# Value products of four heads at once, cross scores in quarters around the context transposes, keys ahead of queries, 14 and 6 warming products

## The chip, the cores and the metric

The kernel runs on the 8 cores of one Trainium2 chip. Each core takes two of the sixteen sequences and all weights; no core waits for another. A core has five engines with instruction streams of their own: TensorE (PE: matrix products and transposes into PSUM), VectorE (DVE), ScalarE (ACT), GpSimd (POOL) and SyncE (SP, which issues transfers). They wait for each other by semaphores, and each takes its stream in order. The metric is the device time of one launch in microseconds, which the slowest of the eight cores sets. Dies are cores 0 to 3 and cores 4 to 7.

## The reference

Two transformer layers on x of 16 sequences x 128 tokens x 256. The change touches the first two of six steps: causal self-attention with 16 heads of 16 (L_A), and cross-attention to a context of 128 keys at three levels of detail (L_X: the keys, their means over two and over four).

```python
# step 1 (self-attention), x = x + attn(layernorm(x))
scores = einsum('bhqd,bhkd->bhqk', q, k) * rel_emb[clip(|i-j|, 0, 16)]
scores = where(causal, -inf, scores)
ctx = einsum('bhqk,bhkd->bqhd', softmax(scores / sqrt(hd)), v)
out = ctx @ Wo + bo
# step 2 (cross-attention), x = x + gated(layernorm(x)); mha: 16 heads, softmax over the keys
acc = mha(query, k, v)
for _ in range(2):              # 64, then 32 keys
    k, v = downsample(k), downsample(v)
    acc = acc + mha(query, k, v)
hier = acc / 3
# steps 3 to 6: mixture of experts, gated linear attention, cross-attention with one head, linear
```

## The kernel before

Each engine has a function with its whole instruction list written out by hand, as calls of small helpers; the order of those calls is the order on the engine. T = 2 sequences (t = 0, 1) go through the stages alternately.

Start: GpSimd zeroes an operand, `keep_warm(16, ...)` runs sixteen 128-column products of it whose results nobody reads (L946), then `ln_T` (L953) transposes the normalized x of both sequences as soon as VectorE has it (`ln_xn`, L1500), `keep_warm(4, ...)` runs four more, and `a_q(0)`, `a_k(0)`, `a_k(1)` (L939) follow when ScalarE has copied the transposed x (`copy_T`, L576).

Self-attention: `a_scores(t)` (L985, L990), `a_lowest` on VectorE (L1522), the exponentials on ScalarE, `a_turn(t, g)` (L999: four heads' probabilities transposed into PSUM), `a_pTs` (ACT, L609: copied to SBUF), `a_av(t, g)` (L1008: for each head of group g one product of its transposed probabilities, 128x128, with its values, 128x17: sixteen values and a column of ones for the sum). `a_norm(t)` on VectorE (L1533, L1535) divides, `a_ctx_T(t)` (L1015) transposes, `a_ctxT` (ACT, L613) copies, `a_out(t)` (L939) is the output product, `a_add(t)` (L1541) adds it to x. For t = 1 the layer norm of step 2 follows from there: L1481, L1483, L1485 on VectorE, L412 on GpSimd, L1500, then `ln_T(L_X,1)`, `copy_T(L_X,1)`, `x_q(1)`.

Cross-attention goes by quarters n = 4t + q of four heads. `x_scores(t, c)` (L1087) makes the scores of the two quarters 2c and 2c + 1: one 512-column product on rows 0 to 63 of the array, one on rows 64 to 127. For each quarter VectorE takes sums and maxima (`x_max`: L1589, L1590; `x_max_low`: L1596, L1598) and the negated bias (`x_negate`, L1606), GpSimd shifts the lower levels (L458, L476), ScalarE exponentiates (`x_exp`, L637; `x_exp_low`, L647), PE transposes in two parts (`x_turn(t, q, 0)`: 4 transposes, `(t, q, 1)`: 3; L1106), ScalarE copies them (`x_pTs`, L655), and `x_av` (L1126) multiplies with the values: 17, 17, 34 and 68 columns, or 17, 17, 34. `x_turn` number m waits for copy m - 2, since two PSUM banks alternate. `x_scores(1,0)` waits for `x_exp(0,2)`, `x_scores(1,1)` for `x_exp(1,0)`.

The order of PE's calls between `x_v_low` (means of the values, L1050) and the middle of the cross-attention, before:

```python
x_v_low(); ln_T(L_X,0); x_q(0); a_av(1,0); a_turn(1,3); x_scores(0,0)
a_av(1,1); a_av(1,2); a_av(1,3); a_ctx_T(1); a_out(1)
x_turn(0,0,0); x_scores(0,1); x_turn(0,0,1); ln_T(L_X,1); x_turn(0,1,0)
x_av(0,0,0); x_q(1); x_turn(0,1,1); x_av(0,0,1); x_scores(1,0)
x_turn(0,2,0); x_av(0,1,0); x_turn(0,2,1); x_av(0,1,1); x_turn(0,3,0)
x_av(0,2,0); x_turn(0,3,1); x_scores(1,1); ...
```

Of the kernel before, what the change touches and what calls it, by code (L numbers as in the profile page):

```python
# [29 lines left out]
VW = HD + 1  # L30
NE = 16
# [62 lines left out]
def build(nc, A, out):  # L94
    with ExitStack() as ctx:
# [229 lines left out]
        def own(t):  # L325
            return 4 * t
# [243 lines left out]
        def _(act):  # L570
# [125 lines left out]
            copy_T(L_A,0)  # L696
            a_queries(0)
            copy_T(L_A,1)
# [36 lines left out]
            x_q(1)
# [200 lines left out]
        def _(pe):  # L936
# [65 lines left out]
            def a_av(t, g):  # L1002
                if g == 0:
                    pe.wait_ge(S["a_v"], t + 1)
                    pe.wait_ge(S["filled"], 3)
                pe.wait_ge(S["a_pT"], t * 4 + g + 1)
                for h in range(4 * g, 4 * g + 4):
                    m = pe.matmul(PS[:, own(t), h * VW:(h + 1) * VW], pT[:, g, (h % 4) * P:(h % 4 + 1) * P], va[:, t, h, :],  # L1008
                                  start=True, stop=True)
# [64 lines left out]
            def x_scores(t, c):  # L1074

                n = t * NQ + 2 * c
                pe.wait_ge(S["x_q"], t + 1)
                pe.wait_ge(S["km"], t * DC + c + 1)
                if n == 0:
                    pe.wait_ge(S["x_vl"], 1)  # L1080
                else:
                    pe.wait_ge(S["x_exp"], n - 1)
                if n == 2:
                    pe.wait_ge(S["a_pT"], 4 + 4)
                for half in range(2):
                    lanes = slice(half * P // 2, (half + 1) * P // 2)
                    pe.matmul(PS[:, S_BANK[(n + half) % 3], :], xq[lanes, t, c, :],  # L1087
                              km[lanes, t, c].rearrange("p h k -> p (h k)"), start=True, stop=True)\
                        .then_inc(S["x_s_ps"], 1)
# [53 lines left out]
            keep_warm(16, 0, xq[:, 0, 0, :])  # L1143
# [332 lines left out]
        def _(dv):  # L1476
# [188 lines left out]
            x_max(0,0)  # L1665
# [433 lines left out]
```

## Time and profile before

| | us |
|---|---|
| median of 3 runs | 171.85 (170.7 to 172.57) |
| the profiled execution | 173.22 |
| span of its slowest core (5) | 171.3 |
| spans of its cores 0 to 7 | 169.1, 169.3, 169.9, 169.0, 170.0, 171.3, 169.9, 168.4 |
| PE busy, share of the span | 162.0, 95% |
| DVE, ACT, POOL busy | 114.5, 94.2, 81.8 |
| chain that ended last, share of PE | 86% |

### The profile page before, as it was taken

How to read it: one execution, taken by the hardware profiler on the slowest of the kernel's cores; microseconds unless marked ns; L12 is line 12 of the kernel's file. 1: busy time of each engine (PE TensorE's matmuls, PEld its weight loads, DVE VectorE, ACT ScalarE, POOL GpSimd, SP SyncE). 2: the span in 40 equal slices, each digit the busy share in tenths (PEclk: the TensorE clock that was granted, in tenths of full speed). 3: DMA queues.
4: the chain of work that ended last, by engine and by line, in shares of the span. 5: the costliest groups of instructions: out<-in, count | busy, mean ns of one | idle time of the engine just before them, and what ended most of it. 6: DMA issues, size and time to landing. Idle time of an engine off the chain costs nothing.

```text
span 171.3 us, 3360 instructions; the slowest of 8 cores (168.4 to 171.3 us)
## 1 busy us (share of the span) xinstructions
PE 162.0 (95%) x1134; PEld 142.4 (83%) x1134; DVE 114.5 (67%) x349; ACT 94.2 (55%) x243; POOL 81.8 (48%) x116
## 2 busy tenths in 40 slices
PE   7999999997999999989999999999998999999873
PEld 7987898866588799869999899999995868898652
DVE  3537470848587795542798588888787479757671
ACT  2013594253589977237954677777541658263320
POOL 4305500394346471515966889999902013024541
PEclk9999987998589999999999999999999999999999
DMA  4999999999600087000000000000000000000001
GB/s 132 194 290 299 328 332 328 321 317 337 218 36 2 4 230 278 4 0 0 0 4 0 2 0 4 0 0 4 2 0 0 2 4 0 0 0 0 4 0 61
DMA packets 4240, 16.00 MB, mean 93 GB/s; under 512 B 1120, under 2 KB 1536, under 8 KB 3200
## 3 DMA queue, kind: packets, MB, share of 16 engines
q1 hardware_dynamic: 3936, 15.72, 29.3%
q8 instruction: 9, 0.15, 0.3%
q10 hardware_dynamic: 288, 0.07, 0.2%
q14 instruction: 7, 0.06, 0.1%
HBM read 15.53 MB, written 0.26 MB: 92 GB/s over the span
## 4 chain that ended last, share of the span: by engine, by line
PE 86%; DVE 6%; ACT 3%; issue 2%; POOL 1%; DVEq 0%; POOLq 0%; ACTq 0%
PE PS L939 20%; PE PS L1247 18%; PE PS L1126 7%; PE PS L1275 6%; PE PS L946 4%; PE PS L1008 4%; PE PS L1106 4%; PE PS L1262 4%; PE PS L1087 3%; PE PS L999 2%; PE PS L953 2%; PE PS L1354 2%; ACT on_chip_xnT L576 1%; PE PS L990 1%; PE PS L1363 1%
## 5 line engine op out<-in xcount | busy, mean ns | idle before, releaser
L1247 PE MATMUL PS<-on_chip_halves 128*128 128x256 f32 x258 | 35.3, 287 | 0.0
L1247 PEld LDWEIGHTS PS<-on_chip_halves 128*128 128x128 f32 x258 | 32.7, 192 | 0.6 <-issue 0.3
L483 POOL TENSOR_TENSOR on_chip_halves<-on_chip_e_gu,on_chip_halves 128x512 fp32r<-128x512 f32 x16 | 21.9, 1371 | 4.9 <-ACT on_chip_halves L680 3.8
L412 POOL TENSOR_TENSOR on_chip_ln_rs<-on_chip_ln_varsb,on_chip_mhalf 128x1 f32<-128x1 f32 x12 | 6.7, 556 | 28.5 <-DVE on_chip_ln_varsb L1485 27.4
L576 ACT ACTIVATE on_chip_xnT<-PS 128x256 f32<-128x256 f32 x12 | 4.6, 384 | 20.3 <-PE PS L953 17.3
L1795 DVE SCALAR_TENSOR_TENSOR on_chip_X<-PS,on_chip_comb_sb,on_chip_X 128x256 f32<-128x256 f32 x34 | 15.0, 477 | 0.5 <-PE PS L1262 0.2
L1783 DVE TENSOR_TENSOR on_chip_work<-PS,on_chip_work 128x256 f32<-128x256 f32 (+1 forms) x22 | 9.3, 422 | 7.9 <-ACT on_chip_work L780 7.9
L1275 PE MATMUL PS<-on_chip_halves 128*128 128x256 f32 x90 | 13.1, 283 | 0.0
L780 ACT ACTIVATE on_chip_work<-PS 128x256 f32<-128x256 f32 (+1 forms) x22 | 8.4, 383 | 7.9 <-PE PS L1247 6.3
L1275 PEld LDWEIGHTS PS<-on_chip_halves 128*128 128x128 f32 x90 | 11.8, 192 | 0.0
L488 POOL TENSOR_TENSOR on_chip_halves<-on_chip_e_dn,on_chip_halves 128x256 fp32r<-128x256 f32 x15 | 11.1, 741 | 0.5 <-ACT on_chip_halves L689 0.5
L483 POOL TENSOR_TENSOR on_chip_halves<-on_chip_s_gu,on_chip_halves 128x512 fp32r<-128x512 f32 (+1 forms) x6 | 7.6, 1285 | 7.6 <-ACT on_chip_halves L680 7.6
L637 ACT ACTIVATE on_chip_work<-PS,on_chip_x_bias_sb 128x128 f32<-128x128 f32 x32 | 9.2, 382 | 3.2 <-DVE on_chip_x_bias_sb L1606 3.2
L1787 DVE TENSOR_TENSOR on_chip_halves<-on_chip_work,on_chip_halves 128x256 fp32r<-128x256 f32 x15 | 10.0, 668 | 0.5 <-ACT on_chip_halves L786 0.5
L655 ACT ACTIVATE on_chip_work<-PS 128x512 f32<-128x512 f32 (+1 forms) x16 | 8.5, 561 | 2.9 <-PE PS L1106 2.9
L1106 PEld LDWEIGHTS PS<-on_chip_const,on_chip_work 128*128 128x128 f32 x56 | 7.1, 158 | 3.4 <-issue 3.2
L680 ACT ACTIVATE on_chip_halves<-on_chip_e_gu 128x512 fp32r<-128x512 f32 x16 | 9.9, 619 | 0.0
L476 POOL TENSOR_TENSOR on_chip_work<-on_chip_work,on_chip_mx 128x256 f32<-128x256 f32 (+1 forms) x16 | 7.8, 512 | 3.7 <-DVE on_chip_mx L1596 3.7
L1522 DVE CUSTOM_DVE_ANT_0 on_chip_work<-PS,on_chip_nA 128x128 f32<-128x128 f32 x32 | 7.2, 288 | 3.5 <-PE PS L990 3.5
L1106 PE MATMUL PS<-on_chip_const,on_chip_work 128*128 128x128 f32 x56 | 9.2, 292 | 0.0
L946 PE MATMUL PS<-on_chip_xq 128*128 128x128 f32 x40 | 7.8, 381 | 1.0 <-POOL on_chip_mhalf L425 1.0
L689 ACT ACTIVATE on_chip_halves<-on_chip_e_dn 128x256 fp32r<-128x256 f32 x15 | 6.3, 418 | 4.4 <-PE PS L1275 4.4
(210 smaller groups left out, 388.1 us busy)
## 6 DMA issues: line engine op xcount, KB each, us to landing
on_chip_e_gu<-e_gu SPq DMA_DIRECT2D x4, 1024.0 KB, 26.0
on_chip_e_dn<-e_dn SPq DMA_DIRECT2D x4, 512.0 KB, 28.9
on_chip_s_gu<-s_gu SPq DMA_DIRECT2D x1, 1408.0 KB, 18.1
on_chip_aw<-aw SPq DMA_DIRECT2D x2, 512.0 KB, 7.3
on_chip_xw<-xw SPq DMA_DIRECT2D x1, 1024.0 KB, 12.1
on_chip_mw<-mw SPq DMA_DIRECT2D x1, 1024.0 KB, 15.5
on_chip_late<-l_vg SPq DMA_DIRECT2D x1, 1024.0 KB, 7.9
on_chip_s_dn<-s_dn SPq DMA_DIRECT2D x1, 768.0 KB, 20.6
```

The costliest lines, as they stand in the source:

```text
L483: gp.tensor_tensor(half_of(wgu_low[b % NW], b), gate_up_of(b), half_of(wgu_high[b % NW].bitcast(F32), b), ALU.subtract).then_inc(S["w_low" ...
L488: gp.tensor_tensor(wdn_low[:, e % NDN], e_dn[:, e, :], wdn_high.bitcast(F32)[:, e % NDN], ALU.subtract)\
L680: act.activation(half_of(wgu_high[b % NW], b), gate_up_of(b), ACT.Copy).then_inc(S["w_high"], 1)
L939: m = pe.matmul(ps, lhsT(c), rhs(c), start=(c == 0), stop=(c == chunks - 1))
L946: pe.matmul(PS[:, bank, 0:P], operand, operand, start=True, stop=True)
L1106: k = pe.transpose(PS[:, bank, i * P:(i + 1) * P], probs, ident)
L1126: k = pe.matmul(PS[:, bank, o:o + VW * max(1, 2 * level)], pT2[:, m % 4, i * P:(i + 1) * P], values, start=True, stop=True)
L1247: m = pe.matmul(ps, half_of(w[b % NW], b)[:, g, c, :], x[:, c, :, :].rearrange("p t k -> p (t k)"), start=(i == 0), stop=(i == len(steps) ...
L1275: m = pe.matmul(down_sum(b, t), h[:, b % NW, t * P:(t + 1) * P], w[:, e % NDN], start=(i == 0), stop=(i == len(halves) - 1))
L1783: dv.tensor_tensor(hh[0:n, b % NH, :], ups, sg[up, b % NU, :], ALU.mult).then_inc(S["hh"], 1)
L1787: dv.tensor_tensor(hh_low[:, b % NW, :], hh[:, b % NH, :], hh_high.bitcast(F32)[:, b % NW, :], ALU.subtract).then_inc(S["hh_low"], 1)
L1795: return dv.scalar_tensor_tensor(out=X[:, t], in0=ps, scalar=comb[:, t, w:w + 1], in1=X[:, t], op0=ALU.mult, op1=ALU.add)
```

## The change

- `a_av`: the product of head h takes the values of heads h to h + 3 as its moving operand (68 columns, `AV_HEADS = 4`; at the last heads 51, 34, 17). Only its first 17 result columns stay, since the next head's product writes over the others.
- Start: 14 warming products ahead of the first transposes and 6 behind them, and `a_k(0)` ahead of `a_q(0)`; on ScalarE `copy_T(L_A,1)` ahead of `a_queries(0)`.
- `x_score(t, q)` makes one quarter's scores, and waits for `x_exp` of quarter n - 3; `x_scores` is two calls of it. Quarter 2 stands between `a_av(1,3)` and `a_ctx_T(1)`, quarter 3 between `a_ctx_T(1)` and `a_out(1)`.
- `a_av(1,0)` and `a_turn(1,3)` stand around `ln_T(L_X,0)`, `a_av(1,1)` ahead of `x_scores(0,0)`; two more warming products stand ahead of `x_av(0,0,0)`; `x_av` (0,0,0), (0,0,1) and (0,1,0) stand one place earlier each.
- ScalarE and VectorE: `x_exp(0,1)`, the copies and `x_negate` are put in an order to match.

```diff
             def a_av(t, g):
...
                 for h in range(4 * g, 4 * g + 4):
-                    m = pe.matmul(PS[:, own(t), h * VW:(h + 1) * VW], pT[:, g, (h % 4) * P:(h % 4 + 1) * P], va[:, t, h, :],
-                                  start=True, stop=True)
+                    n = min(AV_HEADS, H0 - h)
+                    m = pe.matmul(PS[:, own(t), h * VW:(h + n) * VW], pT[:, g, (h % 4) * P:(h % 4 + 1) * P],
+                                  va[:, t, h:h + n, :].rearrange("p h d -> p (h d)"), start=True, stop=True)
...
-            def x_scores(t, c):
-
-                n = t * NQ + 2 * c
+            def x_score(t, q):
+
+                n, c, half = t * NQ + q, q // 2, q % 2
                 pe.wait_ge(S["x_q"], t + 1)
                 pe.wait_ge(S["km"], t * DC + c + 1)
-                if n == 0:
-                    pe.wait_ge(S["x_vl"], 1)
-                else:
-                    pe.wait_ge(S["x_exp"], n - 1)
+                pe.wait_ge(S["x_vl"], 1)
                 if n == 2:
                     pe.wait_ge(S["a_pT"], 4 + 4)
...
+                if n > 2:
+                    pe.wait_ge(S["x_exp"], n - 2)
+                lanes = slice(half * P // 2, (half + 1) * P // 2)
+                pe.matmul(PS[:, S_BANK[n % 3], :], xq[lanes, t, c, :], km[lanes, t, c].rearrange("p h k -> p (h k)"),
+                          start=True, stop=True).then_inc(S["x_s_ps"], 1)
...
-            keep_warm(16, 0, xq[:, 0, 0, :])
+            keep_warm(14, 0, xq[:, 0, 0, :])
...
-            keep_warm(4, 0, xq[:, 0, 0, :])
+            keep_warm(6, 0, xq[:, 0, 0, :])
+            a_k(0)
             a_q(0)
-            a_k(0)
             a_k(1)
...
             x_v_low()
+            a_av(1,0)
             ln_T(L_X,0)
+            a_turn(1,3)
             x_q(0)
-            a_av(1,0)
-            a_turn(1,3)
+            a_av(1,1)
             x_scores(0,0)
-            a_av(1,1)
             a_av(1,2)
             a_av(1,3)
+            x_score(0,2)
             a_ctx_T(1)
+            x_score(0,3)
             a_out(1)
             x_turn(0,0,0)
-            x_scores(0,1)
             x_turn(0,0,1)
+            keep_warm(2)
+            x_av(0,0,0)
             ln_T(L_X,1)
             x_turn(0,1,0)
-            x_av(0,0,0)
+            x_av(0,0,1)
             x_q(1)
             x_turn(0,1,1)
-            x_av(0,0,1)
+            x_av(0,1,0)
             x_scores(1,0)
             x_turn(0,2,0)
-            x_av(0,1,0)
```

The first place is PE's stream from the first `ln_T` of step 2 to `a_out(1)` and the transposes behind it. Names are as in the kernel (`va` the values, `late` the keys by head, `cx` the context, `vx` and `vlow` the cross values). Before:

```order
L953 MATMUL PS<-on_chip_const,on_chip_xn 128x128 x2
L939 MATMUL PS<-on_chip_xnT,on_chip_xw 128x128 x4
L1008 MATMUL PS<-on_chip_va,on_chip_work 128x17 x4
L999 MATMUL PS<-on_chip_const,on_chip_work 128x128 x4
L1087 MATMUL PS<-on_chip_late,on_chip_xq 128x512 x2
L1008 MATMUL PS<-on_chip_va,on_chip_work 128x17 x12
L1015 MATMUL PS<-on_chip_const,on_chip_cx 128x128 x2
L939 MATMUL PS<-on_chip_aw,on_chip_cxT 128x256 x2
L1106 MATMUL PS<-on_chip_const,on_chip_work 128x128 x4
L1087 MATMUL PS<-on_chip_late,on_chip_xq 128x512 x2
```

And of the change, from the value products that now come first:

```order
L954 MATMUL PS<-on_chip_const,on_chip_xn 128x128 x2
L1000 MATMUL PS<-on_chip_const,on_chip_work 128x128 x4
L940 MATMUL PS<-on_chip_xnT,on_chip_xw 128x128 x4
L1011 MATMUL PS<-on_chip_va,on_chip_work 128x68 x4
L1088 MATMUL PS<-on_chip_late,on_chip_xq 128x512 x2
L1011 MATMUL PS<-on_chip_va,on_chip_work 128x68 x5
L1011 MATMUL PS<-on_chip_va,on_chip_work 128x51
L1011 MATMUL PS<-on_chip_va,on_chip_work 128x34
L1011 MATMUL PS<-on_chip_va,on_chip_work 128x17
L1088 MATMUL PS<-on_chip_late,on_chip_xq 128x512
L1018 MATMUL PS<-on_chip_const,on_chip_cx 128x128 x2
L1088 MATMUL PS<-on_chip_late,on_chip_xq 128x512
```

The second pair of scores, which stood side by side behind the first transposes of the quarters, stands apart now, one on each side of the context transposes.

The second place is ScalarE's stream around the query copy of sequence 1 (L665 before, L666 now). Before:

```order
L576 ACTIVATE on_chip_xnT<-PS 128x2x128
L655 ACTIVATE on_chip_work<-PS 128x384
L655 ACTIVATE on_chip_work<-PS 128x512
L637 ACTIVATE on_chip_work<-PS,on_chip_x_bias_sb 128x128 x4
L665 ACTIVATE on_chip_xq<-PS,on_chip_cols 128x128 x2
L647 ACTIVATE on_chip_work<-on_chip_work 128x256
```

And of the change:

```order
L577 ACTIVATE on_chip_xnT<-PS 128x2x128
L690 ACTIVATE on_chip_halves<-on_chip_e_dn 128x256
L656 ACTIVATE on_chip_work<-PS 128x512
L666 ACTIVATE on_chip_xq<-PS,on_chip_cols 128x128 x2
L638 ACTIVATE on_chip_work<-PS,on_chip_x_bias_sb 128x128 x4
L648 ACTIVATE on_chip_work<-on_chip_work 128x256
```

The exponentials of quarter 2 (L637, L638) stood ahead of the query copy and stand behind it now.

## Rows read from the trace of the kernel before

**Rows 1.** Spans and mean granted clock of the cores.
```profile
core 0: 169.1 us, clock 0.990
...
core 2: 169.9 us, clock 0.980
...
core 5: 171.3 us, clock 0.969
...
core 7: 168.4 us, clock 0.990
```
**Rows 2.** Busy time by stretch, core 5: length, PE, PEld, DVE, ACT, POOL, PEclk, DMA, GB/s.
```profile
19.50:24.20 4.70, 4.70 (x47) 4.65 (x43) 4.26 (x36) 3.37 (x10) 0.18 (x1) 1.00 1.00 314
24.20:27.60 3.40, 3.40 (x11) 2.86 (x11) 0.68 (x2) 1.92 (x7) 0.00 (x0) 0.50 0.97 335
...
41.30:48.10 6.80, 5.89 (x16) 3.20 (x17) 4.46 (x12) 4.19 (x14) 1.93 (x4) 0.50 0.70 223
...
58.00:67.00 9.00, 9.00 (x82) 8.95 (x83) 7.12 (x17) 7.28 (x25) 4.49 (x10) 1.00 0.70 226
```
**Rows 3.** The same by stretch, core 7.
```profile
36.20:39.00 2.80, 2.79 (x25) 2.69 (x24) 2.34 (x5) 0.39 (x2) 1.81 (x4) 1.00 1.00 285
...
40.70:44.10 3.40, 3.40 (x10) 2.57 (x12) 2.01 (x8) 1.55 (x5) 1.14 (x3) 0.50 0.97 348
```
**Rows 4.** Timeline of PE, core 7: start, length, records, idle before and who ended it.
```profile
31.82 0.41 PE L953 MATMUL PS<-on_chip_const,on_chip_xn 128*128 128x128 f32 x2
32.70 1.16 PE L939 MATMUL PS<-on_chip_xnT,on_chip_xw 128*128 128x128 f32 x8 [0.47 <-ACT on_chip_xnT L576]
...
36.13 2.85 PE L1008 MATMUL PS<-on_chip_va,on_chip_work 128*128 128x17 f32 x24
39.79 0.44 PE L1015 MATMUL PS<-on_chip_const,on_chip_cx 128*128 128x128 f32 x2 [0.81 <-DVE on_chip_cx L1535]
40.70 2.08 PE L939 MATMUL PS<-on_chip_aw,on_chip_cxT 128*128 128x256 f32 x4 [0.47 <-ACT on_chip_cxT L613]
...
45.28 0.41 PE L953 MATMUL PS<-on_chip_const,on_chip_xn 128*128 128x128 f32 x2
...
46.99 1.11 PE L939 MATMUL PS<-on_chip_xnT,on_chip_xw 128*128 128x128 f32 x8
...
48.95 1.13 PE L1087 MATMUL PS<-on_chip_late,on_chip_xq 64*128 64x512 f32 x4
...
54.00 0.70 PE L1087 MATMUL PS<-on_chip_late,on_chip_xq 64*128 64x512 f32 x2
```
**Rows 5.** Timeline of PE, core 7, narrow stretches: two score records, four output-product records.
```profile
35.07 0.70 PE L1087 MATMUL PS<-on_chip_late,on_chip_xq 64*128 64x512 f32 x2
...
63.65 1.08 PE L939 MATMUL PS<-on_chip_xw,on_chip_cxT 128*128 128x256 f32 x4
```
**Rows 6.** Timeline of ACT, core 7, from `x_exp(0,0)` to `x_pTs(0,1,1)`.
```profile
38.61 1.14 ACT L637 ACTIVATE on_chip_work<-PS,on_chip_x_bias_sb 128x128 f32<-128x128 f32 x4 [2.83 <-DVE on_chip_x_bias_sb L1606]
...
46.88 1.20 ACT L637 ACTIVATE on_chip_work<-PS,on_chip_x_bias_sb 128x128 f32<-128x128 f32 x4
48.14 0.62 ACT L665 ACTIVATE on_chip_xq<-PS,on_chip_cols 128x128 f32<-128x128 f32 x2
...
50.15 0.52 ACT L655 ACTIVATE on_chip_work<-PS 128x384 f32<-128x384 f32 x1
```
**Rows 7.** Timeline of DVE, core 7: the second half of `a_norm(1)`.
```profile
39.32 0.42 DVE L1535 TENSOR_TENSOR on_chip_cx<-PS,on_chip_o_inv 128x256 f32<-128x256 f32 x1
```
**Rows 8.** Timeline of PE, core 0, start.
```profile
8.14 0.44 PE L953 MATMUL PS<-on_chip_const,on_chip_xn 128*128 128x128 f32 x2 [0.17 <-DVE on_chip_xn L1500]
8.41 1.06 PE L946 MATMUL PS<-on_chip_xq 128*128 128x128 f32 x8
```
**Rows 9.** Timeline of PE, core 5, start.
```profile
0.99 6.75 PE L946 MATMUL PS<-on_chip_xq 128*128 128x128 f32 x32 [0.99 <-POOL on_chip_mhalf L425]
7.58 0.60 PE L953 MATMUL PS<-on_chip_const,on_chip_xn 128*128 128x128 f32 x4
```

More of the change, by code:

```diff
@@ L30 @@
 VW = HD + 1
+AV_HEADS = 4
 NE = 16
@@ L696, in _ @@
             copy_T(L_A,0)
+            copy_T(L_A,1)
             a_queries(0)
-            copy_T(L_A,1)
             a_vals(0)
@@ L723, in _ @@
             x_exp(0,0)
+            x_exp_low(0,0)
             a_ctxT(1)
-            x_exp_low(0,0)
+            x_exp(0,1)
+            x_pTs(0,0,0)
+            x_pTs(0,0,1)
             x_exp_low(0,1)
-            x_pTs(0,0,0)
             dn_high(0)
-            x_exp(0,1)
+            copy_T(L_X,1)
             dn_high(1)
-            copy_T(L_X,1)
-            x_pTs(0,0,1)
             x_pTs(0,1,0)
+            x_q(1)
             x_exp(0,2)
-            x_q(1)
             x_exp_low(0,2)
@@ L1072, in x_q, with x_scores @@
                 m.then_inc(S["x_q_ps"], 1)
-            def x_scores(t, c):
-                n = t * NQ + 2 * c
+            def x_score(t, q):
+                n, c, half = t * NQ + q, q // 2, q % 2
                 pe.wait_ge(S["x_q"], t + 1)
                 pe.wait_ge(S["km"], t * DC + c + 1)
-                if n == 0:
-                    pe.wait_ge(S["x_vl"], 1)
-                else:
-                    pe.wait_ge(S["x_exp"], n - 1)
+                pe.wait_ge(S["x_vl"], 1)
                 if n == 2:
                     pe.wait_ge(S["a_pT"], 4 + 4)
[L1085 to L1089, printed above, removed]
+                if n > 2:
[3 more added lines that the diff above has]
+                          start=True, stop=True).then_inc(S["x_s_ps"], 1)
+            def x_scores(t, c):
+                x_score(t, 2 * c)
+                x_score(t, 2 * c + 1)
             def x_turn(t, q, j):
@@ L1665, in _ @@
             x_max(0,0)
+            x_negate(0,0)
             x_max_low(0,0)
-            x_negate(0,0)
             a_norm(1)
             x_max(0,1)
+            x_negate(0,1)
             x_max_low(0,1)
-            x_negate(0,1)
             a_add(1)
```

## Prediction

> **What bounds the kernel now.** First the spans of the cores. They run from 168.4 to 171.3 us, and the slower ones have the lower mean clock [rows 1]. A mean of 0.990 over some 169 us is 3.4 us at half clock, 0.980 is 6.8 us and 0.969 is 10.6 us. So the cores differ less by what they do than by how long TensorE is held at 1.2 GHz.
>
> Next the busy time by stretch, to see where. On core 5 there are two such stretches: 24.2 to 27.6 and 41.3 to 48.1 [rows 2]. Core 7 has one, 40.7 to 44.1 [rows 3]. What did PE do before each? Ahead of 24.2 it was busy all the time, 4.70 of 4.70 us, with 17-column value products and transposes [rows 2]. Ahead of 40.7 it ran 24 records of 17-column products for 2.85 us, then waited 0.81 us for the context and 0.47 us for its copy [rows 4]. So idle time alone doesn't make the clock fall: at 24.2 there was none.
>
> Then the timelines from 31.8 us on. On core 7 PE waits 0.47 us ahead of x_q(0), 0.81 ahead of a_ctx_T(1) and 0.47 ahead of a_out(1) [rows 4]. From x_scores(1,0) at 48.95 to the end it waits for little: what reaches that point earlier ends earlier, if ScalarE keeps up.
>
> **The value products.** Sixteen products of 17 columns become mostly 68 columns, for both sequences. The 24 records take 2.85 us, about 0.11 us a record; the 8 records of 128 columns at 46.99 take 1.11 us, the last one's own length included, also about 0.11 us a record [rows 4]. If 128 columns cost what 17 do, 68 cost nothing; that row excludes a price, and nothing speaks for a gain in the products themselves. What they may give is the clock. I take it that wider products keep it up both times. The lower bound is nothing (the falls stay), the upper bound all of it. For core 5's first stretch, 3.4 us at half clock, the most is 1.7 us; I take 1.5. For the second, cores 0 and 2 differ by 3.4 us at half clock and by 0.8 us of span [rows 1]: I take 0.9 for the second half of the long stretch. The first half is in the walk below.
>
> **The walk on core 7**, from the end of x_v_low at 31.82 to x_scores(1,1), 54.00 before [rows 4].
>
> a_av(1,0) (0.90, eight records of 0.11) goes first, then ln_T, then a_turn(1,3) covers the 0.47 us wait. x_scores(0,0) has a_av(1,1) ahead of it now: 0.90 - 0.47 = 0.43 later. The last value product ends 0.47 earlier, at 38.5 instead of 39.0. a_norm(1), whose second half started at 39.32 [rows 7], then stands behind x_max_low(0,0) on VectorE, which itself came 0.43 later, so the context gains only 0.4: a_ctx_T at 39.4.
>
> The quarters of scores. The pair x_scores(0,0) is four records; two of them start together, 0.70 us for both, at 35.07 [rows 5], and all four take 1.13 us [the row at 48.95, rows 4]. They stand on different rows of the array and run side by side. Taken apart by the transposes they can't. Alone, a quarter costs between half of 1.06 us (0.53, if the array were the limit) and the full 1.06 (if each record keeps its pace). I take 1.06, since the two records of one quarter follow each other also in the pair. So 1.06 us of PE become 2.12, of which the two waits of 0.81 and 0.47 hide 1.28 less what the earlier context had already taken. Result: x_score(0,2) 38.35 to 39.4, a_ctx_T to 39.7, x_score(0,3) to 40.7, a_out(1) at 40.7 as before.
>
> This is where a rule of the Trainium skill speaks against the change: "TensorE: Matmul & The Clock Gate", section "Part 3: Packing small matmuls", says that products on disjoint row groups of the array run at the same time when they are issued together. The trace agrees, by the two records of rows 5. By the rule a quarter alone costs the 1.06 I take. At 0.53 x_score(0,3) would end at 40.2 and a_out(1) wait for its copy until 40.35, so the sum would be 0.35 us less.
>
> a_out(1) took 2.08 us at half clock; the like product took 1.08 us at full [rows 4, 5]. So it ends at 41.6 instead of 42.8. Behind it comes the chain a_add(1), layer norm, ln_T(L_X,1): 2.5 us from 42.8 to 45.28, now 41.6 to 44.1. Meanwhile PE has, at 0.11 us a record, x_turn(0,0) (seven records, 0.8), two warming products (four, 0.45) and x_av(0,0,0) (eight, 0.9): until 43.6, so it waits 0.45. x_q(1), with x_turn(0,1,0) (four records) and x_av(0,0,1) (six) ahead, starts at 45.4 instead of 46.99, and its records are done at 46.5.
>
> Now ScalarE. x_exp(0,0) starts at 38.2 (38.61 before). But x_exp(0,2) stands behind x_q(1)'s copy: 46.5, 0.62 for the copy, so 47.1, against 46.88 before [rows 6]. It takes 1.20. x_score(1,1) waits for it: 48.3. So the second product of x_scores(1,0) starts no sooner than 48.3, and PE is through at 49.3. Before, that was 50.0, and x_av(0,1,0) (0.9) was still to come. PE's lead is 0.7 + 0.9 = 1.6 us there. ScalarE has none: x_exp(0,2), 0.2 late, then x_exp_low, x_exp(0,3) and x_pTs(0,1,1), which before started at 50.15 and is now ready at 50.35. x_turn(0,2,1) waits for it: 0.6 us. x_turn(0,3,0) waits for the next copy, 0.15 us. With that x_scores(1,1) starts at 53.2 instead of 54.0. **Gain of the walk: 0.8 us.** All behind it follows PE.
>
> **The start.** Warming records take 0.11 us at full clock, two a product [rows 8]. On core 0 x arrives late: ln_T waits for VectorE at 8.14 [rows 8], the two products fewer in front gain nothing, the two more behind cost 4 x 0.11 = 0.45 us. On core 5 the first sixteen end at 7.7, at a pace of 0.21 a record, after x was ready [rows 9]: four records fewer gain 0.85, four more cost 0.45: 0.4 gained. Between, a core may wait for its weights: no change. Keys ahead of queries cost and bring nothing: PE has no idle time between these products and a_scores to give.
>
> **The sum.** The profiled execution took 173.22 us, 1.92 more than core 5's 171.3. Core 5: 171.3 - 1.5 - 0.9 - 0.8 - 0.4 = 167.7. Core 2: 169.9 - 0.9 - 0.8 + up to 0.45 = 168.2 to 168.65. Core 0: 169.1 - 0.8 + 0.45 = 168.75, the slowest now. With 1.92: 170.67, so 170.6. The median of 171.85 less 1.92 is 169.9, what core 2 shows: the profiled execution is one with an unlucky core. Against the median the forecast is 0.7% less.
>
> **The rivals.**
> *ScalarE isn't the limit.* If x_q(1)'s copy comes earlier than I walked, the waits of 0.75 (second product of x_scores(1,0)), 0.6 and 0.15 go: 1.5 us more, 169.1. For it: the exponentials of quarter 1, which stood behind a_out(1), no longer do, so ScalarE has less queued when the copy is wanted. Against: the copy needs x_q(1), which needs a chain of 2.5 us that nothing shortens. Chance 0.17.
>
> *The clock still falls for part.* The walk's gain shrinks: a_out(1) at half clock gives back 1.0 us, of which 0.5 to 0.9 is left behind the waits, on one core or another: 171.4. For it: PE still waits 0.45 at 43.6 and x_av stays narrow. Chance 0.18.
>
> *Slower: the clock falls later and for long.* The new order has x_av(0,0,0), a wait, and transposes in a row at 42.7 to 45, and waits of 0.6 and 0.15 at 50. If the clock falls there for 6.8 us on one core, that core pays twice 0.9 and loses its 0.45 at the start and half of the walk's gain: 168.75 + 1.8 + 0.4 = 170.95, 172.9 with 1.92. It decides once 1.3 us are lost. Against: from 58 to 67 the same mix of narrow products and transposes without a wait held 1.00 [rows 2]. Chance 0.1.
> The Trainium skill has a rule on this side, in "TensorE: Matmul & The Clock Gate", "Part 4: PE-mode transpose": a transpose doesn't count as work for the clock gate. By it the seven transposes ahead of the warming products would not hold the clock, and this rival's 172.9 would come about. The trace is against it as far as it goes, by the stretch from 58 to 67.
>
> *The change of the products does nothing, only the order does.* Then core 5 keeps its first fall: 167.7 + 1.5 = 169.2, 171.1. Chance 0.1, near the forecast.
>
> **How the numbers follow.** The forecast has 0.45, the others 0.17, 0.18, 0.1 and 0.1. The predicted time is 170.6. The range goes from 169.1 (ScalarE not the limit) to 172.2, between the third and the slower rival; some 0.17 is left out. About 1% is what a measurement of this kernel can tell from no change: 170.1 and 173.6 against the median. Faster by over 1% is the first rival and half of the forecast's own spread of 0.6 us on the low side, 0.4. Slower by over 1% needs the slower rival and more: 0.06. Within 1%: 0.54.
>
> **What would show it.** The clock: 1.00 from 24 to 28 and from 39 to 48 on all cores. The products: value products of 68 columns about 0.11 us a record. The quarters: x_score(0,2) and x_score(0,3) near 1.0 us each, the second ended by 40.7 on core 7's time. The waits: PE idle ahead of ln_T(L_X,1) (0.45), at the second product of x_scores(1,0), and ahead of x_turn(0,2,1) for ScalarE's copies. The start: 0.45 us lost on a core whose x comes late, 0.4 gained where it comes early. The prediction is wrong if the clock shows another stretch at 0.50, or if x_scores(1,1) starts under 52.5 or over 54 on core 7's time.

## The result, and the profile after

| | before | after |
|---|---|---|
| median on one chip, us | 171.90 | 169.99 |
| ratio | | 0.9897, interval 0.9861 to 0.9934 |
| the profiled execution | 173.22 | 169.86 |
| span of its slowest core | 171.3 (core 5) | 167.9 (core 5) |

The kernel is 1.0% faster (0.7% to 1.4% by the interval). 170.6 was forecast, with 169.1 to 172.2 around it. In some executions of any of these kernels cores of one die or of both stay at a lower clock for long, and medians and ratios leave these out, with those over 1.5% above the fastest of their kernel.

The spans of the cores after, against [rows 1]:
```profile
core 0: 167.3 us, clock 1.000
...
core 2: 167.4 us, clock 1.000
...
core 5: 167.9 us, clock 1.000
...
core 7: 167.6 us, clock 1.000
```
The spread of 168.4 to 171.3 has become 167.3 to 167.9, and no core has lost any clock. Core 5 gained 3.4 us, core 7 only 0.8: the gain of a core goes with what its clock had lost. (Core 0, at 0.990 like core 7, gained 1.8; x came 1.64 us earlier to it in this execution, see below.)

Busy time by stretch, core 5, as [rows 2] (length, PE, PEld, DVE, ACT, POOL, PEclk, DMA, GB/s):
```profile
19.50:24.20 4.70, 4.70 (x44) 4.65 (x43) 4.21 (x36) 3.37 (x11) 0.01 (x1) 1.00 0.98 342
24.20:27.60 3.40, 3.40 (x19) 2.99 (x19) 0.68 (x2) 2.88 (x10) 0.00 (x0) 1.00 0.98 341
39.00:48.10 9.10, 8.92 (x60) 6.93 (x58) 7.32 (x21) 6.47 (x22) 4.25 (x10) 1.00 0.64 208
```
The first stretch has nearly the same work as before, 44 records for 47 in 4.70 of 4.70 us; the value products in it are wider. Behind it 19 records fit in 3.4 us instead of 11. Both stretches that were at 0.50 are at 1.00.

Timeline of PE, core 7, as [rows 4] (start, length, records, idle before and who ended it):
```profile
31.54 1.00 PE L1011 MATMUL PS<-on_chip_va,on_chip_work 128*128 128x68 f32 x8
...
35.17 1.14 PE L1088 MATMUL PS<-on_chip_late,on_chip_xq 64*128 64x512 f32 x4
36.24 1.96 PE L1011 MATMUL PS<-on_chip_va,on_chip_work 128*128 128x68 f32 x16
38.13 1.12 PE L1088 MATMUL PS<-on_chip_late,on_chip_xq 64*128 64x512 f32 x2
39.18 0.44 PE L1018 MATMUL PS<-on_chip_const,on_chip_cx 128*128 128x128 f32 x2
39.55 1.12 PE L1088 MATMUL PS<-on_chip_late,on_chip_xq 64*128 64x512 f32 x2
40.61 1.13 PE L940 MATMUL PS<-on_chip_aw,on_chip_cxT 128*128 128x256 f32 x4
...
45.50 1.14 PE L940 MATMUL PS<-on_chip_xnT,on_chip_xw 128*128 128x128 f32 x8
...
47.74 1.83 PE L1088 MATMUL PS<-on_chip_late,on_chip_xq 64*128 64x512 f32 x4
...
50.40 0.52 PE L1110 MATMUL PS<-on_chip_const,on_chip_work 128*128 128x128 f32 x3 [0.24 <-ACT on_chip_work L656]
...
53.12 1.13 PE L1088 MATMUL PS<-on_chip_late,on_chip_xq 64*128 64x512 f32 x4
```
The waits of 0.47, 0.81 and 0.47 us are gone; in their place stand a value product, `a_turn(1,3)` and the two quarters. A quarter alone takes 1.05 us (38.13 to 39.18), as much as a pair side by side (1.07, from 35.17 to 36.24): the quarters trade idle time for products. At 47.74 a pair takes 1.83 instead of 1.13: its second product waits for `x_exp(0,2)` on ScalarE, which ends at 48.3 (run 4 tests that). From the first record behind `x_v_low` to `x_scores(1,1)` it is 53.12 - 31.54 = 21.58 us; before it was 54.00 - 31.82 = 22.18.

### The profile page after: what moved, and what is told of

Read it like the earlier page. It is cut to its first block, busy times and chain, and to the rows that moved or that the text cites. A ratio compares the mean times of both kernels' runs of the same rounds, so it can differ in the third digit from the quotient of the medians.

```text
span 167.9 us, 3377 instructions; the slowest of 8 cores (167.3 to 167.9 us)
## 1 busy us (share of the span) xinstructions
PE 160.0 (95%) x1138; PEld 141.1 (84%) x1138; DVE 113.2 (67%) x349; ACT 94.0 (56%) x243; POOL 81.8 (49%) x116
## 4 chain that ended last, share of the span: by engine, by line
PE 83%; DVE 6%; ACT 4%; issue 2%; POOL 2%; DVEq 0%; POOLq 0%; ACTq 0%
PE PS L940 19%; PE PS L1253 19%; PE PS L1281 6%; PE PS L1130 6%; PE PS L947 5%; PE PS L1011 4%; PE PS L1268 4%; PE PS L1110 3%; PE PS L1088 3%; PE PS L954 2%; PE PS L1000 2%; PE PS L1360 2%; PE PS L991 1%; PE PS L1369 1%; ACT on_chip_work L638 1%
## 5 line engine op out<-in xcount | busy, mean ns | idle before, releaser
L638 ACT ACTIVATE on_chip_work<-PS,on_chip_x_bias_sb 128x128 f32<-128x128 f32 x32 | 9.4, 409 | 2.9 <-DVE on_chip_x_bias_sb L1612 2.9
L1595 DVE TENSOR_REDUCE on_chip_work<-PS 128x256 f32<-128x512 f32 x8 | 5.5, 686 | 5.0 <-PE PS L1088 4.8
L1130 PE MATMUL PS<-on_chip_vx,on_chip_work 128*128 128x17 f32 x64 | 8.7, 249 | 0.0
```

The lines of the kernel that those rows point to most:

```text
L638: k = act.activation(scores_of(n, 0)[:, i, :], PS[:, S_BANK[n % 3], i * P:(i + 1) * P], ACT.Exp, bias=x_bias[:, n % 2, i:i + 1], scale=flo ...
L1130: k = pe.matmul(PS[:, bank, o:o + VW * max(1, 2 * level)], pT2[:, m % 4, i * P:(i + 1) * P], values, start=True, stop=True)
```

## The experiments

All times are medians in us, ratios are to the kernel before on the same chip. Runs 1 to 4 were on one chip (the kernel before: 173.24), 5 to 8 on a second (170.58 to 173.83, but for one execution of 192.93), 9 to 11 on a third (one execution of 172.2 only), 12 on its own (172.97). Beside the result's own chip, the changed kernel itself ran only on the chip of runs 1 to 4. Runs 7 and 8 are compared with run 6, which differs from it in its start alone; what is said against the changed kernel for runs 6 and 9 to 12 goes from chip to chip. The measure by which I tell causes apart is the walk's: from the first record behind `x_v_low` to `x_scores(1,1)`, with the clock of that stretch. "Order" stands for all of the change in that part other than the width: TensorE's order with the two warming products, the quarters, and the orders on ScalarE and VectorE.

| kernel, core | from | to | us | at 1.2 GHz in it |
|---|---|---|---|---|
| before, 7 | 31.82 | 54.00 | 22.18 | 3.4 us |
| wide products alone, 2 | 31.59 | 52.72 | 21.13 | none |
| order alone, 2 | 31.59 | 54.22 | 22.63 | 3.4 us |
| order alone, 0 | 32.17 | 56.33 | 24.16 | 6.8 us |
| after, 7 | 31.54 | 53.12 | 21.58 | none |
| after, with the pair again, 0 | 32.31 | 53.80 | 21.49 | none |
| after, `x_exp(0,2)` first, 7 | 31.23 | 51.88 | 20.65 | none |
| old order, wide, filled, 0 | 31.97 | 53.10 | 21.13 | none |

**1. The changed kernel again**, as the yardstick.

> The changed kernel itself, so that the experiments of this chip have it beside them. Expected by every theory: 0.99 of the kernel before, near 170.0 us, the clock at 1.00 on all cores.

170.46, ratio 0.9881 (0.9804 to 0.9958), no core under 0.999. It is half a microsecond slower than on the first chip. In the profiled execution (170.45) one reason shows: on core 5 the first statistics of x start late, and that core ends last, at 168.6. Timeline of DVE, core 5:
```profile
5.17 0.43 DVE L1487 BATCH_NORM_STATS2 on_chip_ln_st<-on_chip_X 128x6 f32<-128x256 f32 x1 [2.36 <-DMA on_chip_X<-x]
```

**2. Wide products alone**, in the kernel before.
```diff
+AV_HEADS = 4
-                    m = pe.matmul(PS[:, own(t), h * VW:(h + 1) * VW], pT[:, g, (h % 4) * P:(h % 4 + 1) * P], va[:, t, h, :],
-                                  start=True, stop=True)
+                    n = min(AV_HEADS, H0 - h)
+                    m = pe.matmul(PS[:, own(t), h * VW:(h + n) * VW], pT[:, g, (h % 4) * P:(h % 4 + 1) * P],
+                                  va[:, t, h:h + n, :].rearrange("p h d -> p (h d)"), start=True, stop=True)
```

> The kernel before with the 68-column value products alone; order and warming products as before. My theory (the wider products hold the clock at both places): the stretch at 0.50 near 24 us is gone on all cores and in all executions, and the one near 40 us too or nearly; slowest core about 168.3, 170.2 us, 0.99 of before. Rival (only the filled waits hold the second stretch): the first is gone, but each core still has 3.4 us or more at half clock behind 40 us, mean clocks 0.98 to 0.99, and 171.2 us. Rival (width does nothing): clocks as before, 171.9 us.

171.01, ratio 0.9914 (0.9874 to 0.9954), near the first rival's 171.2 and not my 170.2. The first fall is gone on all eight cores; the second is still there on five of them: I had expected it gone or nearly gone. Busy time by stretch, core 0:
```profile
24.20:27.60 3.40, 3.40 (x19) 3.02 (x19) 0.68 (x2) 2.89 (x11) 0.00 (x0) 1.00 0.98 334
38.00:41.10 3.10, 1.82 (x14) 1.48 (x14) 2.16 (x8) 1.79 (x7) 1.43 (x3) 1.00 1.01 340
41.10:44.50 3.40, 3.40 (x10) 2.19 (x11) 1.80 (x8) 1.72 (x7) 1.32 (x3) 0.50 0.71 242
```
On cores 2, 4 and 6 it doesn't fall, and there the old order can be read at full clock. Timeline of PE, core 2:
```profile
31.59 0.42 PE L954 MATMUL PS<-on_chip_const,on_chip_xn 128*128 128x128 f32 x2
...
39.58 0.44 PE L1017 MATMUL PS<-on_chip_const,on_chip_cx 128*128 128x128 f32 x2 [0.81 <-DVE on_chip_cx L1537]
40.49 1.13 PE L940 MATMUL PS<-on_chip_aw,on_chip_cxT 128*128 128x256 f32 x4 [0.47 <-ACT on_chip_cxT L614]
...
52.72 1.13 PE L1089 MATMUL PS<-on_chip_late,on_chip_xq 64*128 64x512 f32 x4
```
With all its waits the old order needs 21.13 us at full clock, 0.45 less than the new one. The spans agree: on this chip the cores at 1.00 have a mean of 167.33 (23 cores) here and of 167.83 (32) in the changed kernel, with some 0.2 of the difference from the start (run 6). So the 0.6 us that core 7 gained in this part is 1.05 for the clock less 0.45 for the order.

**3. The order alone**: the changed kernel with 17 columns again.
```diff
-AV_HEADS = 4
+AV_HEADS = 1
```

> The changed kernel with AV_HEADS = 1, so the value products have 17 columns again; everything else as in the change. My theory: without width the clock falls again near 24 us on some cores, and near 38 us on most; 171.5 us and mean clocks between 0.97 and 0.99. Rival (the order alone holds the second stretch, width only the first): cores at 1.00 or 0.98 only, 170.5 us. Rival (width is for nothing): all cores at 1.00, 170.0 us. The price of the columns themselves is read from records of the value products: 0.11 us a record at full clock as in the changed kernel if width is free.

174.62 (174.46 to 175.56), ratio 1.0116 (0.9984 to 1.0248); two more executions, 177.52 and 179.26, have a core with a mean clock of 0.942. I had expected 171.5. The interval reaches 1.00, so that it is slower than the kernel before is not shown; but in the profile all eight cores lose clock at the second place and three of them (5, 6, 7) at the first too. Busy time by stretch, core 6, then core 0:
```profile
20.00:24.60 4.60, 4.60 (x39) 4.45 (x38) 3.78 (x29) 4.35 (x13) 0.00 (x0) 1.00 1.02 333
24.60:28.00 3.40, 3.40 (x11) 2.66 (x10) 0.00 (x0) 1.81 (x7) 0.00 (x0) 0.50 0.98 341
```
```profile
35.00:39.40 4.40, 4.40 (x31) 3.24 (x29) 2.41 (x7) 2.06 (x7) 2.96 (x5) 1.00 1.02 340
39.40:46.20 6.80, 6.80 (x18) 3.77 (x17) 3.25 (x10) 2.64 (x9) 1.78 (x5) 0.50 0.69 245
```
On core 0 PE is busy for all of the 4.40 us ahead of the fall, without a wait, and the clock falls all the same, and for twice as long. Filling the waits doesn't hold the clock while the products are narrow. The prices, against the same order at full clock, from core 2 here (timeline of PE) and core 0:
```profile
31.59 0.96 PE L1011 MATMUL PS<-on_chip_va,on_chip_work 128*128 128x17 f32 x8
...
54.22 1.13 PE L1088 MATMUL PS<-on_chip_late,on_chip_xq 64*128 64x512 f32 x4
```
3.4 us at 1.2 GHz cost 22.63 - 21.58 = 1.05 us (1.25 and 1.49 on cores 6 and 5, where they come later), 6.8 us cost 2.58.

**4. The exponential first**: the changed kernel with ScalarE's two entries in the order of before.
```diff
             x_pTs(0,1,0)
-            x_q(1)
             x_exp(0,2)
+            x_q(1)
```

> The changed kernel with x_exp(0,2) ahead of x_q(1) on ScalarE, as the kernel before had it. My theory (from quarter 2 on ScalarE sets the time, since x_exp(0,2) stands behind a copy that waits 0.8 us for x_q(1)): x_exp(0,2) starts at 45.9 instead of 47.2, the second product of x_scores(1,0) no longer waits, the waits of 0.24 at the transposes go; x_scores(1,1) 0.5 to 0.8 us earlier, 169.4 us. Rival (the copy of x_q(1), late by 0.4 us then, is what PE waits for next, or VectorE's maxima aren't ready): x_scores(1,0) starts 0.4 later as a pair, nothing gained, 170.0 us.

169.72, ratio 0.9838 (0.9761 to 0.9916), 0.74 less than the changed kernel on the same chip (all four executions, 169.47 to 170.12, lie under all four of run 1, 170.31 to 170.72). The timeline of ACT, core 7, of the changed kernel and then of this one:
```profile
46.68 0.63 ACT L666 ACTIVATE on_chip_xq<-PS,on_chip_cols 128x128 f32<-128x128 f32 x2 [0.82 <-PE PS L940]
47.19 1.14 ACT L638 ACTIVATE on_chip_work<-PS,on_chip_x_bias_sb 128x128 f32<-128x128 f32 x4
```
```profile
45.43 1.15 ACT L638 ACTIVATE on_chip_work<-PS,on_chip_x_bias_sb 128x128 f32<-128x128 f32 x4
46.43 0.66 ACT L666 ACTIVATE on_chip_xq<-PS,on_chip_cols 128x128 f32<-128x128 f32 x2
```
The exponential fills the 0.82 us that ScalarE had idled for `x_q(1)`. Counted from the first record behind `x_v_low` it starts at 14.20 us instead of 15.65, and the pair behind it runs side by side again:
```profile
47.43 1.13 PE L1088 MATMUL PS<-on_chip_late,on_chip_xq 64*128 64x512 f32 x4
```
The stretch takes 20.65 us instead of 21.58: ScalarE's queue was the limit, by 0.93 us.

**5. Two heads**, 34 columns.
```diff
-AV_HEADS = 4
+AV_HEADS = 2
```

> The changed kernel with each value product moving two heads (34 columns) instead of four: 32 records in place of 16 wide ones are still the same count of records, only half as wide. Theory (a product of this kind takes 0.11 us a record whatever its width, and what the width gives is TensorE's clock alone): the records stay at 0.11 us, 24 of them in 2.8 us, and the time follows the clock. If 34 columns hold the clock at both places, the time is that of the changed kernel, 170.4; each stretch of 3.4 us at 1.2 GHz costs some 1 to 1.7 us, so with one on the slowest core 171.5 to 172. Between 17 columns (fell at both places) and 68 (at neither) I lean to a fall at the second place on some cores: 171.5. Rival (the gain comes from another thing than the clock, so it should go by halves with the width): about 173 on a chip where the order alone took 176.5, with no difference in the clock rows against the changed kernel.

172.51 (171.96 to 172.75), ratio 0.9987 (0.9941 to 1.0034); five more executions, 175.55 to 176.28, have one or two cores with a mean clock of 0.951. In the profile the first place holds on all cores, the second falls on four (2, 3, 4, 7). The records keep their pace: 24 of 34 columns take 2.83 us, 24 of 17 and of 68 take 2.85. Busy time by stretch, core 2:
```profile
35.00:39.70 4.70, 4.70 (x25) 2.80 (x25) 3.66 (x9) 2.28 (x8) 2.80 (x6) 1.00 0.99 321
39.70:43.10 3.40, 3.40 (x9) 1.86 (x8) 1.02 (x5) 1.15 (x5) 0.98 (x2) 0.50 0.98 322
```
Same order, same count of records, no wait, another width: the second place falls on eight cores with 17 columns (run 3), on four with 34, on none with 68. The clock follows the width; why it does is not shown. The rival (a gain that isn't the clock's) is out, since cores without a fall (0, 1, 5, 6) have 167.2 to 168.0, as with 68 columns.

**6. The start undone.**
```diff
+            a_queries(0)
             copy_T(L_A,1)
-            a_queries(0)
...
-            keep_warm(14, 0, xq[:, 0, 0, :])
+            keep_warm(16, 0, xq[:, 0, 0, :])
...
-            keep_warm(6, 0, xq[:, 0, 0, :])
-            a_k(0)
+            keep_warm(4, 0, xq[:, 0, 0, :])
             a_q(0)
+            a_k(0)
```

> The changed kernel with the start as it was: 16 and 4 warming products, queries ahead of keys. Theory of the prediction: ln_T on a core whose x comes late starts at the same time and a_k's place is reached 0.45 us earlier; on a core whose x comes early it is reached 0.4 us later. Against the changed kernel the slowest core is one with late x, so 0.3 to 0.45 us faster, 170.0, if the clock stays up; on cores with first statistics of x under 4 us 0.4 slower. Rival (the start is hidden behind the weights): no core changes by more than 0.1 us from x's first statistics to a_scores. Rival (six warming products were needed to hold the clock between the transposes of x and the first weights): a stretch at 1.2 GHz in the first 12 us on some cores, and 1 us or more lost.

170.26, no core under 0.999, spans of 166.9 to 167.9 in the profile. Timeline of PE at the start, core 0 of the changed kernel, then core 0 of this one:
```profile
6.50 0.44 PE L954 MATMUL PS<-on_chip_const,on_chip_xn 128*128 128x128 f32 x2 [0.17 <-DVE on_chip_xn L1506]
6.78 1.50 PE L947 MATMUL PS<-on_chip_xq 128*128 128x128 f32 x12
8.12 2.84 PE L940 MATMUL PS<-on_chip_xnT,on_chip_aw 128*128 128x128 f32 x24
```
```profile
6.53 0.82 PE L954 MATMUL PS<-on_chip_const,on_chip_xn 128*128 128x128 f32 x4
7.19 1.06 PE L947 MATMUL PS<-on_chip_xq 128*128 128x128 f32 x8
8.08 2.96 PE L940 MATMUL PS<-on_chip_xnT,on_chip_aw 128*128 128x128 f32 x24
```
Twelve warming records take 1.34 us until the first projection, eight take 0.89: the two products cost 0.45. From x's first statistics to the first projection it is 3.87 or 3.88 us on five cores with 16 and 4, and 4.14 to 4.69 on the three where the sixteen warming products still run when x is ready; with 14 and 6 it is 4.32 to 4.51. What decides is not x alone but also when the warming products end: x's statistics start at 3.87 on core 5 and at 4.08 on core 3 of this run, and the first 32 records take 5.32 us on the one and 6.46 on the other, which has to wait. Both halves of the step are real, and no core's clock depends on them. On the mean of the eight profiled cores the old start is 0.29 us shorter. The 24 projection records take 2.84 us with the keys first (and ScalarE's copy moved with them), and 2.96 with the queries first: 0.12 gained. That leaves the new start some 0.17 us behind; the changed kernel didn't run on this chip, and its medians elsewhere (169.99, 170.46) can't tell so little.

**7. Without the two warming products** ahead of `x_av(0,0,0)`.
```diff
-            keep_warm(2)
```

> The changed kernel without the two warming products ahead of x_av(0,0,0). They take 0.5 us of TensorE (42.3 to 42.9 on core 7), and ln_T(L_X,1) waits 0.17 us behind them for VectorE. Theory 1 (they sit in front of a wait and the columns around them are enough for the clock): the wait grows to 0.6 us or so, the time is the same within 0.2 us, 170.4, the clock 1.00. Theory 2 (they hold the clock where x_av is still of 17 columns): a stretch at 1.2 GHz between 43 and 52 on several cores, 171.5 to 172.5.

171.58 (170.03 to 171.92), against 170.26 for run 6, as theory 2 had it. At full clock they cost nothing: on core 0 PE waits 0.45 us where they stood, and the walk takes 53.55 - 31.97 = 21.58 us, as with them. But without them the clock falls there. Busy time by stretch, core 4:
```profile
41.50:45.30 3.80, 3.17 (x28) 2.83 (x27) 2.99 (x9) 2.70 (x8) 0.96 (x2) 1.00 0.58 217
45.30:52.10 6.80, 6.80 (x28) 5.17 (x28) 3.00 (x9) 4.34 (x16) 2.32 (x5) 0.50 0.03 12
```
The 6.8 us cost core 4 2.06 us of the walk (54.89 - 31.25 = 23.64). Seven of its other executions had one to three such cores, with a mean clock of 0.98, and slowest spans of 169.4 to 170.0. In two of the ten a core falls for much longer: core 7 in the profiled one (184.07), and core 6 in one of 184.71, with a mean clock of 0.907 and a span of 182.8. Core 7:
```profile
45.10:79.20 34.10, 34.10 (x149) 30.17 (x148) 14.19 (x38) 17.15 (x54) 10.30 (x22) 0.50 0.18 68
```

**8. The pair again**: quarters 2 and 3 side by side behind the context transposes.
```diff
             a_av(1,3)
-            x_score(0,2)
             a_ctx_T(1)
-            x_score(0,3)
+            x_scores(0,1)
             a_out(1)
```

> The changed kernel with quarters 2 and 3 of the cross scores as one pair behind the context transposes, instead of one ahead and one behind. The pair takes 1.1 us in place of 2.24. Theory of the prediction (the quarters fill waits, so their 1.1 us more are mostly hidden): TensorE waits 0.8 to 1.0 us for the context and a_out(1) starts within 0.3 us of the 40.6 of the changed kernel (earlier if anything, since the context copy lands behind the pair), x_scores(1,1) within 0.3 us; 170.2 to 170.5 if the clock stays up. Rival (the quarters are there for the clock: without them the wait ahead of the context is long enough to lose it): a stretch at 1.2 GHz at 41 to 45 on some cores, as in the kernel before with wide products alone, and 171.2.

171.30 (170.38 to 171.79), against 170.26 for run 6; the rival had 171.2. Timeline of PE, core 0:
```profile
37.01 1.96 PE L1011 MATMUL PS<-on_chip_va,on_chip_work 128*128 128x68 f32 x16
39.79 0.44 PE L1018 MATMUL PS<-on_chip_const,on_chip_cx 128*128 128x128 f32 x2 [0.82 <-DVE on_chip_cx L1540]
40.16 1.20 PE L1088 MATMUL PS<-on_chip_late,on_chip_xq 64*128 64x512 f32 x4
41.29 1.13 PE L940 MATMUL PS<-on_chip_aw,on_chip_cxT 128*128 128x256 f32 x4
```
From the last value products to `a_out(1)` it is 41.29 - 37.01 = 4.28 us, 0.09 less than the 4.37 with the quarters (36.24 to 40.61). So at full clock the pair is as good; the wait of 0.82 us comes back, and with it a fall of 3.4 us on one core in the profile (6, from 38.9); in eight of the other nine executions one to six cores have a mean clock of 0.99, and slowest spans of 168.8 to 169.9. The quarters are worth what they do for the clock.

**9. The exponential first, and 14 and 4 warming products.**
```diff
-            keep_warm(6, 0, xq[:, 0, 0, :])
+            keep_warm(4, 0, xq[:, 0, 0, :])
...
-            x_q(1)
             x_exp(0,2)
+            x_q(1)
```

> The changed kernel with x_exp(0,2) ahead of x_q(1) on ScalarE and with 14 and 4 warming products in place of 14 and 6. Theory (two warming products behind ln_T cost 0.45 us where x comes late, and nothing is gained by them): on cores with late x the first key product starts 3.9 us after the first statistics of x in place of 4.3, and the span of the slowest core is 0.4 us shorter than with 14 and 6: 169.3 if that one gives 169.7 on this chip. Rival (start hidden): the same as with 14 and 6. Rival (they hold the clock early on): a stretch at 1.2 GHz in the first 15 us, 1 us or more lost.

In each of the eight executions two or four cores have a mean clock near 0.81, so there is no time. Of the cores that ran at 1.00 (28 in all) the spans are 165.7 to 168.5, mean 166.65. From x's first statistics to the first projection it is 3.87 us on core 0, where x is late (5.41).

**10. The old order, filled**: run 2 with warming products in its own waits.
```diff
             a_av(1,3)
+            keep_warm(3)
             a_ctx_T(1)
+            keep_warm(2)
             a_out(1)
             x_turn(0,0,0)
             x_scores(0,1)
             x_turn(0,0,1)
+            keep_warm(2)
```

> The kernel before with the wide products alone, and with warming products in its own waits: three ahead of a_ctx_T(1) (0.66 us in a wait of 0.81), two ahead of a_out(1) (0.45 in 0.47), two ahead of ln_T(L_X,1) (0.45 in 0.50). Theory (the new order of the cross stage is worth what it does for the clock, nothing else; at full clock the old order reaches x_scores(1,1) 44.36 us after the first key product, the new one 44.63): no stretch at 1.2 GHz, or on fewer than the five cores of before; 44.4 us from the first key product to x_scores(1,1); 170.0 to 170.3. Rival 1 (the order itself gains, as my walk had it): 170.9 or more with the clock at 1.00. Rival 2 (filler of 128 columns can't hold it): 3.4 us at 1.2 GHz at 41 on most cores, 171.2 as with wide products alone.

Two executions give a time, 170.08 and 171.15; in the second, the profiled one, cores 4 and 5 lost clock from 142 us on, far behind this change. Ahead of that, no core has a stretch under 1.00, where five of eight had one in run 2. Timeline of PE, core 0:
```profile
38.99 0.92 PE L947 MATMUL PS<-on_chip_const 128*128 128x128 f32 x6
39.95 0.44 PE L1017 MATMUL PS<-on_chip_const,on_chip_cx 128*128 128x128 f32 x2
40.23 0.61 PE L947 MATMUL PS<-on_chip_const 128*128 128x128 f32 x4
40.86 1.13 PE L940 MATMUL PS<-on_chip_aw,on_chip_cxT 128*128 128x256 f32 x4
```
It is 21.13 us to `x_scores(1,1)`, the same as the old order without the filler. The cores at 1.00 have 166.4 to 168.5, mean 167.35, against 167.64 for the changed kernel on the chip of the result. For the clock, three lines of filler do what the new order does, in the profile without its 0.45 us; a time of the two side by side is missing.

**11. Run 4 again**, on this chip.

> The changed kernel with x_exp(0,2) ahead of x_q(1) on ScalarE once more, on the chip of the other two, as the yardstick for both. Theory (ScalarE's queue is the limit at 47 us): 169.7 again, 0.7 us under the changed kernel's 170.0 to 170.5, with the first key product to x_scores(1,1) in 43.7 us in place of 44.63. Rival (its 0.75 us against the changed kernel was the chip's spread): 170.2 or more, and 44.6 us.

One execution gives a time, 169.62. Over all executions the 34 cores at 1.00 have a mean span of 166.87 (167.05 in run 4); the first projection to `x_scores(1,1)` takes 43.68 or 43.69 us on cores 0, 1, 4 and 5, as expected. Against it the 166.65 of run 9 say 0.2 us for the two warming products, less than the 0.45 of a core with late x.

**12. Run 9 again**, for its time.

> The changed kernel with x_exp(0,2) ahead of x_q(1) on ScalarE and 14 and 4 warming products, once more, for its time beside the kernel before. Theory (0.9 us from the exponential, 0.45 us from the start on cores with late x, each read at full clock on single cores): spans of 166 to 167.5, 169.0 to 169.5, a ratio of 0.98 to 0.985. Rival (the slowest core is another one each time and the gains don't add up on it): 169.7 or more, as with the exponential alone.

169.22 (168.57 to 169.56), ratio 0.9779 (0.9746 to 0.9813), within what was expected. That is faster than the kernel before by 1.9% to 2.5%; the changed kernel, on two other chips, is at 0.9897 (0.9861 to 0.9934) and 0.9881 (0.9804 to 0.9958).

## Why the prediction was right, and where it was not

The time, the sign and the cause (the clock) came as forecast. The forecast was 0.6 us too high, since the core it took for the slowest was not; and the walk's gain was not split into the clock's and the order's, which have opposite signs.

**The value products: right.** 24 records of 68 columns take 2.8 us, 0.11 us a record. The clock holds at both places, on all cores. Core 5's first fall was taken at 1.5; it is 1.67 (from the first projection to `x_v_low`, 23.11 us on core 5 and 21.44 on core 7 of the kernel before). The second half of the long fall was taken at 0.9; it is 0.87 (22.18 on core 7; 33.75 to 56.80 on core 5 is 23.05), and 1.04 to 1.11 by cores 2, 3 and 6.

**The walk: nearly the right size, its parts not.** 0.8 was forecast, 0.6 measured. Its places came as walked: quarters of 1.06 (1.05), `a_out(1)` 8.9 us behind `x_v_low` (9.07), the second product of `x_scores(1,0)` waiting 0.75 (0.70), a wait for ScalarE ahead of `x_turn(0,2,1)` (0.24 for 0.6; the 0.15 at `x_turn(0,3,0)` did not come). PE is through with `x_scores(1,0)` 17.97 us behind `x_v_low`, 0.5 later than walked, and the shorter waits give only part of that back. But the walk compared the new order at full clock with the old one at half. The prediction says that the first half of the long fall is in the walk, and has 1.0 us for `a_out(1)` there. But it never walks the old order at full clock, so that the order's own share stayed unknown, and the last rival, in which only the order works, keeps all of the 0.8. Run 2 has the old order at full clock: 21.13 us. The order by itself costs 0.45 us, and `x_q(1)` ahead of `x_exp(0,2)` costs twice that (run 4), so the rest of the order brings some 0.5.

**The rule on row groups: right, and it decided little.** That products on disjoint rows run at the same time ("TensorE: Matmul & The Clock Gate", "Part 3: Packing small matmuls", in the Trainium skill) holds here: 1.05 us a quarter, 1.07 a pair. But the second 1.05 us lies in PE's own wait: run 8 gets back only 0.09.

**The start: each half right in sign, the sum missed.** The 0.45 lost on core 0 came (4.33 for 3.88). Core 5 was to gain 0.4 and gained 0.2 (4.51 for 4.71). Keys ahead of queries were put at nothing and bring 0.12 (run 6). What failed is the term that made core 0 the slowest at 168.75. It took over the arrival of x from one execution. First statistics of x, core 0, before and then after:
```profile
5.43 0.43 DVE L1481 BATCH_NORM_STATS2 on_chip_ln_st<-on_chip_X 128x6 f32<-128x256 f32 x1 [2.63 <-DMA on_chip_X<-x]
```
```profile
3.79 0.43 DVE L1487 BATCH_NORM_STATS2 on_chip_ln_st<-on_chip_X 128x6 f32<-128x256 f32 x1 [0.99 <-DMA on_chip_X<-x]
```
x came 1.64 us earlier, and core 0 ended at 167.3, not 168.75. Where x is late again, as on core 5 of run 1 (5.17), that core ends at 168.6 and the time is 170.46. So the 170.6 of the forecast is what this kernel does when x is late on its slowest core, and not the usual case. Core 5, the slowest in the profile, was forecast at 167.7 and measured 167.9, in part by errors that cancel. Of its 3.4 us, forecast as 3.6, the first fall is 1.67 (for 1.5), the part from `x_v_low` to `x_scores(1,1)` 23.05 - 21.58 = 1.47 (for 0.9 and 0.8), the start 0.20 and the keys 0.12 (for 0.4), and x came 0.15 later.

**The rivals.** ScalarE was the limit, as the forecast had it; take that limit away by another order, as run 4 does, and the time is 169.72, 0.6 over the 169.1 of that rival. The clock that falls for part of it (171.4) is what runs 7 and 8 show (171.58, 171.30), once a filler or the quarters are missing: the change stands close to that edge. The slower rival did not occur here; its place was right, since the fall of run 7 starts at 45.3 and lasts 6.8 us. "TensorE: Matmul & The Clock Gate", "Part 4: PE-mode transpose", in the Trainium skill says that a transpose doesn't count as busy for the clock gate in the way a product does. The 172.9 that the prediction drew from it did not come (all cores stay at 1.00 with seven transposes ahead of the two warming products), but these runs don't refute the rule: from 42 us on the mix is of transposes and narrow products, and without the two products of 128 columns in it the clock falls. Which of the two kinds was too little, no run here tells apart.

## What to carry to other kernels

Read the clock of each core first, and when a reorder is costed, walk the old order at full clock too: else a loss by the order hides in the clock's gain, as 0.45 us did here. When products are narrow and the clock falls behind them, try more columns where a record costs the same (0.11 us from 17 to 128 here), and products of 128 columns as filler in the waits that are left. Where work is moved within an engine's order to hold the clock, try such a filler beside it: it may do the same for less (run 10). When a queue entry is moved ahead on an engine, ask what it waits for: `x_q(1)` cost 0.93 us by idling 0.82 us of ScalarE in front of an exponential that was ready.

## What the hardware did that I had not expected

- The clock falls with TensorE busy all the time (4.40 of 4.40 us in run 3, 4.70 of 4.70 in run 5), and in run 2 the same order with the same waits holds it on three cores and loses it on five. Core 2, which held it, has the very stretch of core 0 (above), 1.82 of 3.10 us busy:
```profile
38.00:41.10 3.10, 1.82 (x13) 1.43 (x12) 2.26 (x6) 1.96 (x7) 1.14 (x3) 1.00 0.97 338
```
  What differs between those cores, no run here shows.
- In the stages up to `x_scores(1,1)` the profiled falls last 3.4 or 6.8 us, but for the long one of run 7. Within the walk one of 3.4 us costs 0.81 us (run 2, core 3) to 1.55 (run 8, core 6), one of 6.8 us 2.06 (run 7, core 4) to 2.65 (run 5, core 4); ahead of `x_v_low` 3.4 us cost 1.67. That the rest is hidden where TensorE waits anyway is likely, but not shown.
- Some falls are longer. Core 7 of run 7 stayed at 1.2 GHz from 45.1 to 79.2 us and took 182.2 us, and another execution of that run has a core like it (182.8). The mean clocks of 0.951 and 0.942 in runs 5 and 3 would be some 17 and 20 us, by the same reckoning as 0.990 for 3.4; those executions have no trace. Why a fall lasts so long, no run here shows.
- At the start the clock row can't be taken at its word: on core 5 of the kernel before, 32 warming records take 6.75 us [rows 9], about 0.21 each, where such records take 0.11 later on, and yet the clock of every microsecond from 1 to 7 is given as 1.00.
